# Skewed attention weights laid out with four heads interleaved, in SBUF and in DRAM

**Profiler page.** One profiled execution on the slowest core, in us unless ns is written; L12 is line 12 of the kernel. 1 busy time (PEld: TensorE's weight loads), 2 busy tenths in 40 slices (PEclk: granted clock), 3 DMA queues, 4 the chain that ended last, 5 costly groups with the idle time before them and its releaser, 6 DMA issues.

```text
span 1465.3 us, 24044 instructions
## 1 busy us (share of the span) xinstructions
PE 1037.4 (71%) x9172; PEld 546.0 (37%) x9173; DVE 1074.0 (73%) x1574; ACT 1109.1 (76%) x556; POOL 1075.4 (73%) x329
## 2 busy tenths in 40 slices
PE   6149924666768777876877787788787878519885
PEld 5148821112224323322422332333232235318775
DVE  4425566778897998889789798888979888504745
ACT  3025526999999999989998999999999997114543
POOL 2544416999899899978989998997898894513353
PEclk9999967999999999999989999998999999659998
DMA  8111160000453138047133604814541384793133
GB/s 277 41 50 55 54 240 29 0 0 1 116 80 94 61 79 151 1 116 116 59 100 55 135 1 116 128 47 116 73 101 59 72 159 130 167 122 102 42 102 105
DMA packets 131512, 130.09 MB, mean 89 GB/s; under 512 B 74537, under 2 KB 110802, under 8 KB 130386
## 3 DMA queue, kind: packets, MB, share of 16 engines
q1 hardware_dynamic: 125394, 118.12, 35.4%
q0 software_dynamic: 4864, 10.00, 2.4%
q10 hardware_dynamic: 1152, 0.53, 0.1%
HBM read 72.18 MB, written 56.44 MB: 88 GB/s over the span
## 4 chain that ended last, share of the span: by engine, by line
POOL 46%; ACT 15%; PE 14%; issue 11%; DVE 8%; DMA 3%; DVEq 2%; POOLq 0%; SPq 0%; ACTq 0%
POOL A L574 41%; ACT A L650 7%; ACT A L656 6%; PE CT L1236 6%; POOL sorted_tokens L548 4%; PE ACC L1251 2%; DVEq L332 2%; PE CT L1210 1%; DVE A L983 1%; PE ACC L1288 1%; DMA sorted_tokens<-LT,A 1%; DVE A L938 1%; PE MX L1358 1%; DVE X L954 1%; DMA A<-sorted_tokens 1%
## 5 line engine op out<-in xcount | busy, mean ns | idle before, releaser
L574 POOL TENSOR_TENSOR A<-DPAD 128x4092 f32<-128x4092 f32 (+5 forms) x96 | 691.9, 7228 | 70.4 <-PE ACC L1288 69.6
L1288 PE MATMUL ACC<-A,WSEL 128*32 128x512 f32 (+15 forms) x4032 | 501.0, 612 | 187.7 <-ACT A L650 154.6
L983 DVE SCALAR_TENSOR_TENSOR A<-SPAD,PCOL,CT 128x1022 f32<-128x1022 f32 (+15 forms) x504 | 597.0, 1246 | 49.2 <-PE ACC L1288 49.0
L650 ACT ACTIVATE A<-A,BDMG 128x3072 f32<-128x3072 f32 (+15 forms) x128 | 456.2, 3564 | 10.4 <-POOL A L574 9.8
L656 ACT ACTIVATE A<-A 128x3072 f32<-128x3072 f32 (+15 forms) x128 | 444.5, 3473 | 22.9 <-DVE A L983 22.9
L1288 PEld LDWEIGHTS ACC<-A,WSEL 128*32 128x32 f32 x4032 | 113.6, 111 | 463.1 <-issue 216.8
L574 POOL TENSOR_TENSOR A<-DPAD,DNOW 128x3072 f32<-128x3072 f32 (+3 forms) x32 | 218.4, 6824 | 48.0 <-DVE DPAD L967 40.9
L557 POOL DMA_INDIRECT expert_outputs<-A x88 | 86.3, 981 | 170.0 <-DVE A L947 165.1
L623 ACT ACTIVATE A<-A 128x512 f32<-128x512 f32 x88 | 55.4, 629 | 136.5 <-DVE A L930 136.5
L930 DVE TENSOR_TENSOR A<-CT,COLS 128x512 f32<-128x512 f32 x88 | 60.8, 691 | 83.5 <-PE CT L1236 82.6
L548 POOL DMA_INDIRECT sorted_tokens<-LT,A x64 | 62.4, 975 | 53.8 <-issue 39.0
(11 more groups left out here) (188 smaller groups left out, 1175.8 us busy)
## 6 DMA issues: line engine op xcount, KB each, us to landing
R<-band SPq DMA_DIRECT2D x32, 1024.0 KB, 7.5
exponentials<-LT SPq DMA_DIRECT2D x8, 2080.0 KB, 6.3
R<-exponentials SPq DMA_DIRECT2D x8, 2048.0 KB, 12.7
band<-R SPq DMA_DIRECT2D x120, 128.0 KB, 7.0
sorted_tokens<-R SPq DMA_DIRECT2D x2, 3096.0 KB, 11.2
A<-sorted_tokens SPq DMA_DIRECT2D x80, 64.5 KB, 1.9
LT<-expert_outputs SPq DMA_DIRECT2D x8, 512.0 KB, 5.5
band<-V SPq DMA_DIRECT2D x1, 4096.0 KB, 20.0
```

What stands on the lines that cost most here:

```text
L574: pool.tensor_tensor(DQ[m % 2][:, 0:n, lo:T], one, other, ALU.subtract).then_inc(diff_d, 1)
L650: act.activation(quad, quad, ACT.Gelu, bias=BDMG[:, :], scale=-1.0 if negated(m) else 1.0).then_inc(gelu_d, 1)
L983: last = dve.scalar_tensor_tensor(BQ[m % 2][:, i, lo:T], SPAD[:, PAD - back:PAD - back + T - lo], PCOL[:, HORIZON - 1 - j:HORIZON - j], SP ...
L1288: last = pe.matmul(sums[32 * q:32 * q + 32, cols], WSEL[:, kind, k, :], src, start=(k == 0), stop=(k == 3), tile_position=(0, 32 * q), ski ...
```

**Starting point.**

- median of three runs: 1468.05 us (1464.57 to 1469.28)
- profiled execution, its own time: 1467.28 us
- its span: 1465.3 us
- PE / DVE / ACT / POOL busy: 1037.4 / 1074.0 / 1109.1 / 1075.4 us
- L574, differences on POOL: idle before it, waiting for TensorE's L1288: 69.6 us
- L1358, strips: PE busy, mean of one: 65.5 us, 262 ns
- band writes in the hardware queue: 128 issues of 128.0 KB
- packets under 512 B, of all: 74537 of 131512

**Reference program.**

```python
disp_win = _windows(disp, delta)              # delta = 64 past tokens of each token
strain = disp_win - disp[:, :, :, None, :]
bond_act = jax.nn.gelu(strain @ W_strain + rel_emb @ W_pos, approximate=False)
damage_act = jax.nn.gelu(strain @ W_dmg + b_dmg, approximate=False)
logits = bond_logits - 10.0 * damage
weights = jax.nn.softmax(logits, axis=-1)
out = jnp.einsum('bntd,bntde->bnte', weights, val_win)
```

**Patch.** Within the 8 heads, groups of four alternate element by element. The slot and the band row hold (group of 4 heads, query, head in the group) in place of (head, query). A DRAM write of 64 keys has runs of 4 * 64 floats, where it had runs of 64 floats, and moves on by four floats per key. VectorE's copy takes the same elements in another order. A strip reads its 64 to 128 queries with a step of four floats, where it read them one beside the other. Bytes, matmuls, DMAs and waits are the same in number.

```diff
         WT = [R[:, GROUPS * T + i * HH * HORIZON:GROUPS * T + (i + 1) * HH * HORIZON].rearrange(
-            "p (h j) -> p h j", h=HH) for i in range(4)]
+            "p (g j k) -> p g j k", g=HH // 4, k=4) for i in range(4)]
...
-        BW = [bw.rearrange("p i (h c) -> p i h c", h=HH) for bw in BWF]
+        BW = [bw.rearrange("p i (g c k) -> p i g c k", g=HH // 4, k=4) for bw in BWF]
...
         def wt_slot(v, n):
-            return YT[:, (n - 4) * BANK:(n - 3) * BANK].rearrange("p (h j) -> p h j", h=HH) \
+            return YT[:, (n - 4) * BANK:(n - 3) * BANK].rearrange("p (g j k) -> p g j k", g=HH // 4, k=4) \
                 if v == UNITS - 1 and n >= 4 else WT[n % 4]
...
                         to = bass.AP(tensor=band_d.tensor, offset=(n * P + z * KEYS) * HH * BANDW,
-                                     ap=[[HH * BANDW + 1, KEYS], [BANDW, HH], [1, HORIZON]])
-                        queue.dma_start(to, wt_slot(v, n)[z * KEYS:(z + 1) * KEYS, :, :]
+                                     ap=[[HH * BANDW + 4, KEYS], [4 * BANDW, HH // 4], [1, 4 * HORIZON]])
+                        queue.dma_start(to, wt_slot(v, n)[z * KEYS:(z + 1) * KEYS, :, :, :].rearrange("p g j k -> p g (j k)")
                                      ).then_inc(band_written[n], 16)
...
-                            dve.tensor_copy(wt_slot(v, blk), MX[blk % 2][:, :].rearrange("p (j h) -> p h j", h=HH)
+                            dve.tensor_copy(wt_slot(v, blk), MX[blk % 2][:, :].rearrange("p (j g k) -> p g j k", g=HH // 4, k=4)
                                             ).then_inc(wt_ready, 1)
...
                     return pe.matmul(MX[bank][32 * q:32 * q + 32, at:at + width],
                                      V[keys, blk, q, 16 * r:16 * r + 32],
-                                     bands[keys, i, 4 * r + q, first:first + width],
+                                     bands[keys, i, r, first:first + width, q],
                                      start=start, stop=False, tile_position=(z * KEYS, 32 * q),
                                      skip_group_check=True)
```

More of the change, by code:

```diff
@@ L1352, in numerators @@
                 pe.wait_ge(bw_loaded[c % 2], 16 * (2 * v + c // 2 + 1))
-                bands = LTS_BW[c - 2].rearrange("p i (h c) -> p i h c", h=HH) if v == UNITS - 1 and c >= 2 else \
+                bands = LTS_BW[c - 2].rearrange("p i (g c k) -> p i g c k", g=HH // 4, k=4) if v == UNITS - 1 and c >= 2 else \
                     BW[c % 2]
```

**Effect.** Slower: a run takes 2.2% more time than it did.

The changed kernel takes 1500.32 us (median of four runs, 1498.81 to 1501.56) against 1468.63 us before in the same comparison: a ratio of 1.0218, 95% interval 1.0203 to 1.0234. The kernel became slower by 2.2%, outside the predicted range. The span of the profiled execution went from 1465.3 to 1499.6 us, 34.3 us more.

What follows compares the result with a forecast made beforehand. GpSimd's differences were taken to bound the middle units, DMA alone the chain after the last unit. 1468 us less 15 for the writes plus 2 for stepped reads gave 1455 us, range 1446 to 1484.

Steps and rivals of the forecast that it cites:

- If the 144 strip matmuls still take 4.29 us, nothing is lost: TensorE's strips in a unit: reading with a step of four floats was to cost nothing if their 4.29 us stayed.
- 2 us allowed over all units: Allowance for the stepped strip reads across all units in the likeliest case, added to the forecast time.
- stepped reads that double the strips: Strongest way to slower: 4.3 us more ahead of GpSimd's wait in each of seven units, 30 us, giving 1483 us.
- GpSimd had no slack behind the first strips: Middle units: GpSimd's next difference waits for the reduction ending at 831.79 and starts then, leaving no slack for more.
- The gain of the writes: After the last unit: 2048 packets of 1 KB replace 8192 of 256 B, taking 15 us off the end.
- the two DMA links after the last unit: Last scatter and first tile loads, 24.3 us together before the change, were to shrink to some 9 us.
- the last scatter of tokens: After the last unit: the scatter of sorted tokens was to land in 3 to 5 us instead of 14.69.
- the first tile loads: After the last scatter: the loads for the first expert tile were to take 3 to 6 us instead of 9.65.
- faster landing: Middle units: smaller descriptor counts were to gain nothing, since GpSimd sets the pace and band DMAs have a whole unit to land.
- VectorE's copy cost the same: VectorE's copy, taking the same elements in another order, was expected to cost the same as before.

**Why the prediction was wrong.**

The prediction was 1455 us, range 1446 to 1484; the changed kernel takes 1500.32 us beside 1468.63.

- **The main cause of the slowdown is TensorE's read of the strips with a step of four floats.** The 2176 strip matmuls take 124.3 us of TensorE in place of 65.5. With the step alone, on the old layout and the old writes, the kernel took 1515.96 us beside 1466.33, a ratio of 1.0339 (1.0301 to 1.0378). With the whole change but contiguous reads it took 1456.46 us, a ratio of 0.9926 (0.9898 to 0.9955). Both of these read other elements of the same rows than the sum needs, at the same number of matmuls and DMAs.
- **The step that failed:** "If the 144 strip matmuls still take 4.29 us, nothing is lost", with 2 us allowed over all units as the likeliest case. No row bore that out, and it carried the sign. In the last unit the 144 take 8.07 us, and the step alone cost 49.6 us where the sum had 2. Of the ways named, stepped reads that double the strips and so make the kernel slower is what happened; the prediction gave 0.28 to slower.
- **That way was priced too low,** at 30 us lost and 1483 us in all, and the range ended just above it at 1484. The loss was 41 + 8 us: the first late scatter of tokens starts 40.9 us later, and the stretch from the first expert matmuls to the end takes 7.7 us longer. The price counted only the first stretch of strips in each of seven middle units. A unit has 272 strip matmuls in three stretches, which TensorE now spends (124.3 - 65.5) / 8 = 7.35 us longer on, and some 5.7 us of that reach the pace per unit (0.9 of the 40.9 us are there before the first strips; the rest over seven). GpSimd's waits for TensorE's reductions hold nearly all of it: 108.6 us in place of 70.4 in its largest group of differences. In one middle unit it waits 3.89 us behind the first stretch, where it waited for next to nothing, and later 3.01 us in place of 1.62. VectorE, which stands in order behind the strip sums, is also late with the differences that ScalarE needs (ScalarE's wait for them went from 22.9 to 51.2 us); how much of GpSimd's waiting comes by that way, no run separates. The last unit's strips, 7.3 us longer between expert tiles, were left out of the sum.
- **That GpSimd had no slack behind the first strips was right:** its next difference started 0.12 us after the reduction ended; the same place shows 3.89 us of idle time now.
- **The gain of the writes was right in place and nearly in size, but not in its parts.** It was put at 15 us in the two DMA links after the last unit, the last scatter of tokens (to land in 3 to 5 us) and the first tile loads (3 to 6 us). The way from the first late scatter to the first expert matmuls shrank by 14.4 us (55.0 to 40.6), and by 14.2 with the whole change but contiguous reads; with the old writes and the step alone it stayed at 53.3. The last eight writes are issued in 5.19 us in place of 16.41. But the scatter took 5.94 us, the loads about 2, and the first expert matmuls then waited another 3.2 us, the most of it for a copy of weights on ScalarE that the forecast did not have; that the parts add up to the forecast is in part luck. In the middle units faster landing, 2.7 us in place of 7.0, gained nothing, as forecast: with the new writes and contiguous reads the first late scatter starts no earlier than before (1260.63, before 1257.97). The Trainium skill (DMA: Bandwidth & Descriptors, Specifications) asks for transfers of at least 512 B for full rate, below which the engine reads, modifies and writes. The landing times of 7.0 us for runs of 256 B and 2.7 us for runs of 1 KB agree in direction; what the engine does inside, no run here shows.
- **VectorE's copy cost the same, as forecast:** 0.68 us in the new order.

What the stepped read costs depends on the size of the step. On one and the same trace, 16 passes of 512 columns on the whole array took 7.13, 7.36, 10.98 and 14.57 us at steps of one, two, three and four floats, and on four column positions 1.92, 1.98, 2.88 and 3.79 us. For steps of two to four that is 1.8 ns for each piece of 16 bytes crossed, but it is as well in proportion to the distance covered; steps above four, which would tell the two apart, weren't run. The Trainium skill (Advanced Engine Details and Errata, SBUF Cachelines) says that SBUF has lines of 16 bytes, and that two reads of a line are needed to hide its access time. A step of two floats gives two reads per line, a step of four only one, and these times agree with that sentence. The Trainium skill (SBUF — State Buffer, Door 1: The DMA port swizzle) adds that "how far you can stride for free depends on dtype: 4 fp32". Read as a step of four that costs nothing, this disagrees with the runs: a step of four doubled the time, a step of two was nearly free, and the measurement decides. By that reading the kernel would have come out near the 1456.46 us of the contiguous reads.

**What to carry to other kernels.**

A layout that makes DMA runs longer can be paid for on the engine that reads it: count the matmuls behind it. For fp32 streams these runs give a factor of 1.03 for a step of two floats, 1.5 for three and 2.0 for four; a larger step has to be measured. Where an unmeasured operand form decides the sign, give it an even chance in the forecast and let the range hold its full price, and follow its cost through every in-order engine behind it, not only the nearest wait. The gain here was in one place, the DMA chain after the last unit, while the cost was in every unit; a change of layout for the last unit alone wasn't tried, and what a step of two with runs of 512 B would bring wasn't either.

**What the runs showed of the hardware that was not expected.**

- A stepped read slows TensorE per stream, not by the sum of the streams: one stream and four streams at column positions, on 64 rows or on 128, all slow by nearly the same factor (2.04 on the whole array, 1.97 on four positions, at a step of four).
- Four contiguous streams that start within 16 bytes of each other cost nothing extra: the strips took 65.6 us with such starts and contiguous reads, and 65.5 us with starts 512 B apart.
- At a granted clock of 1.00, the upper level of 2.4 GHz, fp32 passes on the whole array with steps of two, three and four floats all took 1.8 ns for each piece of 16 bytes that they crossed; a contiguous pass took 3.5 ns for each piece.
